# Slots dealt in another order and x loaded in 2 KB pieces on two queues, in a three-layer CIN kernel

**Profiler page.** The page is one execution under the profiler, slowest core; times in us unless marked ns, Lnnn a source line. Parts: engine busy times, 40 slices in busy tenths (PEclk is TensorE's granted clock), DMA queues, the critical chain, the costliest instruction groups (busy, mean ns, idle before and its releaser), DMA issues.

```text
span 2519.9 us, 34423 instructions
## 1 busy us (share of the span) xinstructions
PE 2280.7 (91%) x8256; PEld 1536.7 (61%) x8256; DVE 2020.1 (80%) x1222; ACT 1479.6 (59%) x1670; POOL 2127.8 (84%) x900
## 2 busy tenths in 40 slices
PE   2899999999999999999999999999999999999998
PEld 1566666666666666666666666666666666666665
DVE  3687888888878878878888888788788788888886
ACT  2556656656556566566566565565665665665655
POOL 1688888888888888888888888888888888888888
PEclk9999999999999999999999999999999999999999
DMA  8998888887887888887888888878878888888780
GB/s 196 224 209 202 187 201 192 190 199 188 190 203 184 189 195 191 192 206 180 202 193 188 204 179 194 203 187 188 204 179 195 200 186 200 189 193 198 188 181 17
DMA packets 100919, 477.84 MB, mean 190 GB/s; under 512 B 35288, under 2 KB 37822, under 8 KB 52456
## 3 DMA queue, kind: packets, MB, share of 16 engines
q1 hardware_dynamic: 98496, 475.99, 81.3%
q10 hardware_dynamic: 2408, 1.68, 0.2%
HBM read 475.50 MB, written 15.91 MB: 195 GB/s over the span
## 4 chain that ended last, share of the span: by engine, by line
DVE 36%; PE 19%; issue 18%; ACT 16%; POOL 10%; DVEq 1%; DMA 1%; ACTq 0%; POOLq 0%
DVE z L591 26%; ACT z_h L473 12%; POOL z_l L601 10%; PE acc L380 8%; DVE z_l L601 6%; PE acc L387 6%; PE acc L401 5%; DVE z_psum L591 3%; ACT h L478 3%; DMA x_bc<-w_rows 1%; ACT direct L482 0%; DVEq L565 0%; ACTq L471 0%; DVEq L595 0%; ACTq L534 0%
## 5 line engine op out<-in xcount | busy, mean ns | idle before, releaser
L601 POOL TENSOR_TENSOR z_l<-z,z_h 128x1024 fp32r<-128x1024 f32 (+1 forms) x896 | 2127.6, 2401 | 387.7 <-ACT z_h L473 379.9
L591 DVE TENSOR_TENSOR z<-x_bc,h 128x2048 f32<-128x2048 f32 x576 | 1308.6, 2281 | 332.0 <-PE acc L401 181.9
L473 ACT ACTIVATE z_h<-z 128x1024 fp32r<-128x1024 f32 (+1 forms) x896 | 920.7, 1055 | 895.9 <-DVE z L591 894.3
L387 PE MATMUL acc<-z_h,w_h 128*128 128x512 f32 (+1 forms) x2240 | 901.6, 403 | 234.5 <-ACT z_h L473 231.7
L387 PE MATMUL acc<-z_h,w_l 128*128 128x512 f32 (+1 forms) x2240 | 887.6, 396 | 0.0
L401 PE MATMUL acc<-z_l,w_h 128*128 128x512 f32 (+1 forms) x2240 | 840.1, 454 | 1.3 <-POOL z_l L601 1.3
L380 PE MATMUL acc<-z,w_f 128*128 128x512 f32 (+1 forms) x1536 | 722.1, 592 | 0.0
L387 PEld LDWEIGHTS acc<-z_h,w_h 128*128 128x128 f32 (+1 forms) x2240 | 422.0, 188 | 387.0 <-ACT z_h L473 253.5
L401 PEld LDWEIGHTS acc<-z_l,w_h 128*128 128x128 f32 (+1 forms) x2240 | 412.3, 189 | 277.8 <-POOL z_l L601 115.7
L387 PEld LDWEIGHTS acc<-z_h,w_l 128*128 128x128 f32 (+1 forms) x2240 | 422.5, 189 | 95.8
L380 PEld LDWEIGHTS acc<-z,w_f 128*128 128x128 f32 (+1 forms) x1536 | 290.5, 189 | 218.9 <-issue 184.5
(11 more groups left out here) (13 smaller groups left out, 52.1 us busy)
## 6 DMA issues: line engine op xcount, KB each, us to landing
x_bc<-x_halves SPq DMA_DIRECT2D x640, 512.0 KB, 12.8
x_g<-x_pairs SPq DMA_DIRECT2D x64, 1638.0 KB
x_f<-x_pairs SPq DMA_DIRECT2D x64, 234.0 KB
x_pairs<-in_x_t SPq DMA_DIRECT2D x64, 78.0 KB
x_halves<-in_x_t SPq DMA_DIRECT2D x64, 40.0 KB
x_pairs<-in_x_t SPq DMA_DIRECT2D x64, 40.0 KB
x_halves<-in_x_t SPq DMA_DIRECT2D x64, 38.0 KB
out_y<-y_sum SPq DMA_DIRECT2D x128, 16.0 KB, 13.5
```

The lines of the kernel that those rows point to most:

```text
L387: m = nc.tensor.matmul(a[:, :], part[s.layer][0:k, w, :], z_h[0:k, slot, j, :], start=t == 0 and part is w_h, stop=False)
L473: nc.scalar.activation(z_h[0:r, slot, 0:n, :], z_of(s)[0:r, 0:n, :], ACT.Copy).then_inc(zh_made, 1)
L591: nc.vector.tensor_tensor(out, in0, in1, ALU.mult).then_inc(z_made, len(mine))
L601: engine.tensor_tensor(z_l[0:r, lo, 0:n, :], z_of(s)[0:r, 0:n, :], z_h[0:r, hi, 0:n, :], ALU.subtract).then_inc(done, 1)
```

**Timings so far.**

| | before |
|---|---|
| median of three runs (lowest to highest) | 2522.59 us (2521.82 to 2525.02) |
| profiled execution, its own time | 2521.68 us |
| span in the profile | 2519.9 us |
| TensorE busy | 2280.7 us (91%) |
| GpSimd busy | 2127.8 us (84%) |
| VectorE busy | 2020.1 us (80%) |
| ScalarE busy | 1479.6 us (59%) |
| moved by DMA, mean | 477.84 MB, 190 GB/s |

**Computes.**

```python
# x (2048, 39, 16) f32; W0 (39*39, 128), W1 and W2 (39*64, 128)
h = x
for i, (W, b) in enumerate(zip(Ws, bs)):
    z = einsum('bfd,bgd->bfgd', x, h)
    cur = relu(einsum('bfgd,fgl->bld', z, W.reshape(39, Fk, 128)) + b[None, :, None])
    h, direct = (cur[:, :64], cur[:, 64:]) if i != 2 else (None, cur)
    outs.append(direct)
return concatenate(outs, axis=1).sum(-1)
```

**Patch.** The lists of products per layer are new, so that tiles change their kind and some products of z are two tiles wide; the split of layer 2 into parts is 14 and 6 tiles instead of 12 and 8. Places of z, z_h and z_l are dealt out when the list of slots is made. TensorE takes the residue of a slot two slots late instead of one (LATE). The points at which ScalarE does its relus are given relative to the end of each layer. x_bc is loaded straight from the rows of x, without the copy x_halves; its lower 64 partitions on SyncE's queue, its upper 64 on ScalarE's (the first two blocks stay on SyncE's).

```diff
-L1_PRODUCTS = [("P", "P"), ("P", "F"), ("V",), ("P", "P"), ("P", "F"), ("V",)]
-L0_PRODUCTS = [("V",), ("P", "F"), ("V",)]
-L2A_PRODUCTS = [("P", "P"), ("F", "P"), ("P", "F")]
-L2B_PRODUCTS = [("P", "F"), ("P", "P")]
-FIRST_PLACES = [1, 2, 0, 1, 2, 0, 1, 2, 1]
-MID_PLACES = [0, 1, 2, 0, 1, 2, 0, 1, 2, 1]
-LAST_PLACES = [0, 1, 2, 0, 1, 2, 0, 1, 2, 0, 1]
+L1_PRODUCTS = [("V",), ("P",), ("P",), ("P", "P"), ("V",), ("F", "P"), ("P", "F")]
+L0_PRODUCTS = [("V",), ("P",), ("P", "F")]
+L2A_PRODUCTS = [("P",), ("V",), ("P", "F"), ("P",), ("F", "P")]
+L2B_PRODUCTS = [("V",), ("P", "P")]
+PLACES = 3
 ZH_RING = 6
 ZL_RING = 4
...
-NA = 3
+NA_TILES = 2 * sum(len(kinds) for kinds in L2A_PRODUCTS)
+NA = NA_TILES // GROUP
+RELU_L1 = 4
+RELU_L2 = 5
+RELU_L0 = 6
+X_F_AT = 8
+SUM_AFTER = 8
+LATE = 2
 PAIR_ROWS = 59
-LAYOUT_DMAS = 5
+LAYOUT_DMAS = 2
...
+def turns(total, ring):
+    rest = total % ring
+    return iter([n % ring for n in range(total - rest)] + [(ring - rest + 1) // 2 + n for n in range(rest)])
...
         def load_x(queue, b, par, g, halves=(0, 1)):
             for half in halves:
-                rows = x_halves[bass.ds(b, 1), half, GROUP * g:GROUP * (g + 1), :]
-                queue.dma_start(x_bc[64 * half:64 * half + 64, par, GROUP * g:GROUP * (g + 1), :],
-                                rows.to_broadcast([64, GROUP, NCOL])).then_inc(x_loaded[g][par], 16)
+                rows = x_t[2 * GROUP * g + half:min(2 * GROUP * (g + 1), F):2, bass.ds(b * NCOL, NCOL)]
+                n = rows.shape[0]
+                queue.dma_start(x_bc[64 * half:64 * half + 64, par, GROUP * g:GROUP * g + n, :],
+                                rows.unsqueeze(0).to_broadcast([64, n, NCOL])).then_inc(x_loaded[g][par], 16)
+                if n < GROUP:
+                    queue.dma_start(x_bc[64 * half:64 * half + 64, par, T1 - 1:T1, :],
+                                    x_t[F - 1:F, bass.ds(b * NCOL, NCOL)].unsqueeze(0).to_broadcast([64, 1, NCOL])
+                                    ).then_inc(x_loaded[g][par], 16)
...
         def sp_period(sp, p):
...
-                    load_x(sp, p.v + 1, 1 - p.par, g)
+                    load_x(sp, p.v + 1, 1 - p.par, g, (0,))
...
-                    load_x(sp, p.v + 2, p.par, g)
+                    load_x(sp, p.v + 2, p.par, g, (0,))
...
         def pe_period(pe, p):
-            late = None
+            late = []
...
+            def catch_up(n, pos):
+                while len([q for q in late if p.slots[q].kind != "F"]) > n:
+                    q = late.pop(0)
+                    done = 1
+                    while late and p.slots[late[0]].kind == "F":
+                        late.pop(0)
+                        done += 1
+                    pe_low(pe, p, q, done, all_begun(q, pos) and not any(same(n, q) for n in late))
...
+                m = pe_high(pe, p, pos, s.kind == "F" and not late and all_begun(pos, pos))
+                if s.kind == "F" and not late:
+                    m.then_inc(contracted, 1)
                 else:
-                    if late is not None:
-                        pe_low(pe, p, late, 1)
-                    late = pos
+                    late.append(pos)
+                catch_up(0 if s.kind == "F" else LATE, pos)
+            catch_up(0, len(p.slots) - 1)
...
+        def act_load_x(act, p, groups, ahead):
+            for g in groups:
...
+                act.wait_ge(z_made, upto(p, done))
+                load_x(act, p.v + ahead, (p.par + ahead) % 2, g, (1,))
...
         def act_period(act, p):
...
+                if pos == min(end[1, 0] + RELU_L1, min(n for n, s in enumerate(p.slots) if s.layer == 2 and s.ahead == 0) - 1):
+                    act_relu_l1(act, p)
+                    if not first and not last:
+                        act_load_x(act, p, range(NA, NGROUP), 1)
+                if (2, -1) in end and pos == end[2, -1] + RELU_L2:
+                    act_relu_l2(act, p, -1, acc[1])
+                if (0, 1) in end and pos == end[0, 1] + RELU_L0:
+                    act_relu_l0(act, p, 1)
+            if not p.known or p.v + 2 < NBLK:
+                act_load_x(act, p, range(NA), 2)
...
         def dve_period(dve, p):
...
-                if pos == 20:
+                if pos == (end[2, -1] + SUM_AFTER if not first else len(p.slots) - 1):
                     dve_sum(dve, p)
```

More of the change, by code:

```diff
@@ L50, with slots_of @@
     place: Any
-def slots_of(parts, places):
-    out, at = [], iter(places)
-    n = 0
+    high: Any
+    low: Any
+def turns(total, ring):
+    rest = total % ring
+    return iter([n % ring for n in range(total - rest)] + [(ring - rest + 1) // 2 + n for n in range(rest)])
+def slots_of(parts):
+    kinds = [kind for part in parts for product in part[3] for kind in product]
+    at = turns(len([product for part in parts for product in part[3] if product != ("V",)]), PLACES)
+    high, low = (turns(len([kind for kind in kinds if kind != "F"]), ring) for ring in (ZH_RING, ZL_RING))
+    out, n = [], 0
     for layer, ahead, tile, products in parts:
-        for kinds in products:
-            place = None if kinds == ("V",) else next(at)
-            for j, kind in enumerate(kinds):
+        for product in products:
+            place = None if product == ("V",) else next(at)
+            for j, kind in enumerate(product):
                 tiles = tuple(t for t in (tile, tile + 1) if t < (T0 if layer == 0 else T1))
-                out.append(Slot(layer, ahead, kind, tiles, n, j, place))
+                split = kind != "F"
+                out.append(Slot(layer, ahead, kind, tiles, n, j, place, next(high) if split else None, next(low) if split else None))
                 tile += len(tiles)
@@ L65, in slots_of @@
     return out
[L68 to L73, removed]
+FIRST = slots_of([(0, 0, 0, L0_PRODUCTS), (1, 0, 0, L1_PRODUCTS), (0, 1, 0, L0_PRODUCTS), (2, 0, 0, L2A_PRODUCTS)])
+MID = slots_of([(1, 0, 0, L1_PRODUCTS), (2, -1, NA_TILES, L2B_PRODUCTS), (0, 1, 0, L0_PRODUCTS), (2, 0, 0, L2A_PRODUCTS)])
+LAST = slots_of([(1, 0, 0, L1_PRODUCTS), (2, -1, NA_TILES, L2B_PRODUCTS), (2, 0, 0, L2A_PRODUCTS), (2, 0, NA_TILES, L2B_PRODUCTS)])
 ALL, SPLIT, POOLS, DVES = "PVF", "PV", "P", "V"
@@ L109, in upto, with earlier, high_earlier, low_earlier @@
     return p.v * per + (count_in(FIRST, kinds) - per + here)
[L112 to L129, removed]
-def z_earlier(p, pos):
[L134 to L143, removed]
+def earlier(p, pos, same):
+    s = p.slots[pos]
+    before = [(p, at) for at in range(pos - 1, -1, -1)]
+    q = p.before()
+    while q is not None:
+        before += [(q, at) for at in range(len(q.slots) - 1, -1, -1)]
+        for found in before:
+            if same(found[0].slots[found[1]], s, found[0] is p):
+                return found
+        before, q = [], q.before() if p.known else None
+    return next((found for found in before if same(found[0].slots[found[1]], s, True)), None)
+def high_earlier(p, pos):
+    return earlier(p, pos, lambda o, s, here: o.high == s.high)
+def low_earlier(p, pos):
+    return earlier(p, pos, lambda o, s, here: o.low == s.low)
+def z_earlier(p, pos):
+    return earlier(p, pos, lambda o, s, here: o.place == s.place and o.nth == s.nth and not (here and o.product == s.product))
 def last_of(p, layer, ahead):
@@ L183, in sem @@
             return ctx.enter_context(nc.semaphore(name))
-        x_halves = nc.dram_tensor("x_halves", (NBLK, 2, T1, NCOL), fp32, kind="Internal").ap()
         w0_rows = nc.dram_tensor("w0_rows", (2, F, KS * T0, L), fp32, kind="Internal").ap()
@@ L202, in build @@
         x_g = sb("x_g", [P0, T0, NCOL])
-        z = sb("z", [128, 3, 4, NCOL])
+        z = sb("z", [128, PLACES, 4, NCOL])
         z_h = sb("z_h", [128, ZH_RING, 2, NCOL], f32r)
@@ L262, in lay_out @@
             cols = x_t[:, bass.ds(b * NCOL, NCOL)]
[L263 to L268, removed]
+            queue.dma_start(x_pairs[bass.ds(b, 1), 0:F, :][0], cols).then_inc(laid_out[par], 16)
+            queue.dma_start(x_pairs[bass.ds(b, 1), F:PAIR_ROWS, :][0], cols[0:PAIR_ROWS - F, :]).then_inc(laid_out[par], 16)
         def layouts(half):
@@ L274, in load_x, with x_count @@
             for half in halves:
-                rows = x_halves[bass.ds(b, 1), half, GROUP * g:GROUP * (g + 1), :]
-                queue.dma_start(x_bc[64 * half:64 * half + 64, par, GROUP * g:GROUP * (g + 1), :],
-                                rows.to_broadcast([64, GROUP, NCOL])).then_inc(x_loaded[g][par], 16)
-        def x_count(half):
-            return 32 * (half + 1)
+                rows = x_t[2 * GROUP * g + half:min(2 * GROUP * (g + 1), F):2, bass.ds(b * NCOL, NCOL)]
[6 more added lines that the diff above has]
+                                    ).then_inc(x_loaded[g][par], 16)
+        def x_count(g, half):
+            return (48 if g == NGROUP - 1 else 32) * (half + 1)
         def load_x_pairs(queue, b):
@@ L361, in acc_of, with pe_high @@
```

(93 more changed lines are left out.)

**After the run.** The kernel now needs 4.7% less time.

The changed kernel takes 2402.61 us (median, 2401.56 to 2404.62), the kernel before, run beside it, 2522.2 us: a ratio of 0.9527, 95% interval 0.951 to 0.9543. The profiled execution of the changed kernel has a span of 2399.8 us.

A forecast was written before the change was run, and what follows sets the result against it. VectorE was to be the fullest engine: 35.5 us of work plus 1.3 us idle make 36.8 us a block; 64 blocks plus 65 us outside them give 2420 us, range 2335 to 2550, with chance 0.72 of faster.

The forecast's parts named there:

- two terms whose errors cancel: VectorE's block time: 35.5 us of work plus 1.3 us idle, giving 36.8 us a block.
- VectorE's 5 us a block of waiting for a place: Kernel before: VectorE stands about 5 us a block until TensorE or GpSimd has finished reading a place of z.
- the residue taken two slots late: TensorE takes a residue two slots after the rounded part instead of one; should shrink stalls, no separate size given.
- broken runs of GpSimd slots: Runs of GpSimd slots are broken by other slots; should shrink stalls, no separate size given.
- layer 2's 14 tiles: Layer 0's and layer 1's output is awaited behind 14 tiles of layer 2, not 12; should shrink stalls, unsized.
- The feared cost of narrow products taking up a whole place: Milder way to a slower kernel: singles fill one of three places of z and VectorE stalls as before.
- took them as free: Loads are not waited for in the kernel before, though their packets fill 81.3% of the DMA engines.
- the risk in the 2 KB pieces: Strongest way to slower: four times the x_bc packets, a third longer, about 39.5 us of DMA a block, some 2590 us.
- VectorE's work was put at 35.5 us a block: Seven wide products at 2.28 us, five narrow and five more instructions at 1.22, plus 1.2; against 32.7 before.
- VectorE's idle time was put at 1.3 us: Idle time of VectorE taken per block in the changed kernel, giving a block of 36.8 us.
- VectorE would become the fullest engine: VectorE at 35.5 us a block would be the fullest engine, 3 us under the block time of the kernel before.
- its own figure for TensorE: TensorE busy about 35.6 us a block in the kernel before, its work hardly moved by the change.

**Why the prediction was right, and which of its steps were not.**

The batch is worked through in 64 blocks of 32 rows. The forecast of 2420 us (2335 to 2550) met 2402.61 us, and the reason given for the direction held: VectorE's waits for a place of z went, from 5.05 us a block to 0.49 us. That the number came so close is in part luck. The forecast did not see why those waits were there, took loads for free that cost 83 us, and added up a block from two terms whose errors cancel.

- **What the gain is.** The forecast named VectorE's 5 us a block of waiting for a place, and these fell to 0.49 us. The cause is that the kernel before dealt ten products a block over three places, so that one place was taken again two products later, and again two after that; the new lists have twelve. Giving the kernel before a fourth place for that one product, and nothing else of the change, took it from 2522.4 to 2356.4 us (it leaves out the weights' low parts in two layers to make room, with as many matmuls). With the old lists in the changed kernel the waits returned at 5.7 us a block and it took 2685.3 us, in which the late residue and a lower granted clock of TensorE (0.98 instead of 1.00) have a part too.
- **The reasons given for the smaller stalls.** The forecast credited the residue taken two slots late, broken runs of GpSimd slots and layer 2's 14 tiles. It didn't see the table of places, though it stood in the listing. The first of these reasons was worth nothing in the changed kernel: with the residue one slot late it took 2401.3 us. With the old lists it even cost time: ScalarE's relu of layer 1 waited 1.5 us a block for TensorE, which came to the residue later. The other two were not tried by themselves. The feared cost of narrow products taking up a whole place did not come.
- **The loads.** The forecast took them as free as long as the DMA engines kept up, and saw the risk in the 2 KB pieces. The pieces cost no time: with them and all loads from SyncE the kernel took 2319.3 us, with the old copy and 8 KB pieces 2334.9 us, and a block 35.04 us in both. What cost time was issuing the upper halves from ScalarE, 83 us with 2 KB pieces and 71 us with 8 KB pieces, where waits for x_g, a load of layer 0, are a part. ScalarE issues six loads a block of about 0.6 us each (five of 0.48 us with 8 KB pieces), in the same stream as its roundings. VectorE never waited for one of these loads between 400 and 2000 us; its wait for the rounding was 83.8 / 44 = 1.90 us a block with the issues on ScalarE and 24.7 / 46 = 0.54 without, and these 1.37 us are the whole difference between blocks of 36.41 and 35.04 us. With the residue one slot late the block was as long, but only 26.7 us of VectorE's waits were for the rounding, and waits for TensorE and for a place had grown; so the runs show what the issuing costs, and the way it reaches VectorE holds for the changed kernel alone. The Trainium skill says on its page "DMA: Bandwidth & Descriptors", in the section "Issuing engines are not separate DMA queues", that issuing from several engines only saves the sequencer's time of issuing, usually small beside the DMA. The runs agree that a second queue brought nothing (197 GB/s on the mean with two queues, 204 with one), and add that the time of issuing isn't small for the engine that pays it.
- **The sum.** VectorE's work was put at 35.5 us a block and is 33.4 us (1467.98 us busy in 1600, at 36.41 us a block). The sum took each instruction at its mean duration, which overlaps with the next: with all loads from SyncE a product of 2.28 us that starts at 1195.09 us is followed by the next instruction at 1197.29, 2.20 us later. It also took layer 0's product of three tiles, 1.74 us, for one of 2.28 us. VectorE's idle time was put at 1.3 us and is 3.0, of which 1.9 is the wait for the rounding; with the loads from SyncE it is 1.6. The two errors nearly cancel, 36.8 against 36.41 us, and that is luck. Busy time gives the account that holds: VectorE's work rose from 31.5 to 33.4 us a block, its idle time fell from 6.9 to 3.0, and the difference is the 1.96 us that a block gained.
- **What sets the pace.** The forecast said that VectorE would become the fullest engine, at 35.5 us a block, though its own figure for TensorE was 35.6. TensorE stayed the fullest: between 400 and 2000 us of the changed kernel it is busy 1540.93 us, VectorE 1467.98. With the loads back on SyncE, TensorE is busy 99.3% of this stretch, VectorE 95.3% and GpSimd 94.9%, as the windows view of that kernel shows (the stretch and its length, then busy us and instructions of TensorE, its weight loads, VectorE, ScalarE and GpSimd; TensorE's granted clock, DMA share, GB/s):

```profile
400.00:2000.00 1600.00, 1589.48 (x6029) 1124.51 (x6028) 1524.97 (x1051) 1118.35 (x1233) 1517.90 (x640) 1.00 1.00 208
```

That TensorE alone sets the pace there isn't shown: its busy time rests on modelled ends, and its weight loads still wait 28.6 us for ScalarE and 27.7 us for GpSimd in this stretch.

Thus the measured change is two: new lists that take away a wait, worth about 188 us together with the residue two slots late (2522.4 to 2334.9 us with the old loading kept), and loads on ScalarE that give 68 us of it back.

What stays open: the residue two slots late was tried only with ScalarE issuing; and the new lists were not tried with a place taken again too early, so how much of the 21 to 37 us by which they come out below the four-place kernel (with either size of pieces from SyncE) is due to the kinds of tiles isn't known.

**What to carry to other kernels.**

Where buffers are dealt from a fixed table that repeats, look at the wrap: a count of uses that is no multiple of the count of buffers makes a reuse short, and here the two waits a round that came of it were 5 us of a block of 38 us. Issue loads from an engine that has nothing else to do; on ScalarE, whose small steps others wait for, six issues of 0.6 us a block cost 83 us in all. When a change has several parts, measure them crossed, since a gain may hide a loss.

**What the runs showed of the hardware that was not expected.**

Pieces of 2 KB keep the DMA engines busier for about the same bytes, at about the same rate (208 GB/s between 400 and 2000 us, 211 with 8 KB pieces). The page of the kernel with 8 KB pieces and of that with 2 KB pieces, all from SyncE (packets, MB, share of 16 engines):

```profile
q1 hardware_dynamic: 98064, 475.99, 88.3%
```

```profile
q1 hardware_dynamic: 216720, 470.75, 97.3%
```

That is 0.883 x 16 x 2324.7 / 475.99 = 69 us of engine time a MB against 77, or 11% more, and still no engine waited for x_bc in the second kernel's steady state. The DMA engines stand at a share of 1.00 there, so a kernel with a shorter block may find them in its way, which no run here tried.
